# Twelve projection products of a tile: from three in each of four slots to four in each of three slots

**Profiler page.** One profiled execution on the slowest core, in us unless ns is written; L12 is line 12 of the kernel. 1 busy time (PEld: TensorE's weight loads), 2 busy tenths in 40 slices (PEclk: granted clock), 3 DMA queues, 4 the chain that ended last, 5 costly groups with the idle time before them and its releaser, 6 DMA issues.

```text
span 1697.7 us, 27617 instructions
## 1 busy us (share of the span) xinstructions
PE 1617.9 (95%) x7745; PEld 1027.1 (61%) x7745; DVE 1438.4 (85%) x3464; ACT 1475.2 (87%) x3530; POOL 729.0 (43%) x651
## 2 busy tenths in 40 slices
PE   6789999999999999999999999999999999999996
PEld 5556666666656666666666656666666666666643
DVE  5888888889888898888889888898888889888784
ACT  3799898998989989898998989989898998989983
POOL 2134443444543444443444443444443444443345
PEclk9799999999999999999999999999999999999998
DMA  6434343433434334343333434344343333434310
GB/s 198 109 85 103 107 114 89 112 95 108 122 89 113 92 112 104 106 113 95 110 95 108 119 90 115 91 113 102 106 113 94 108 97 109 119 88 106 90 63 26
DMA packets 117167, 175.17 MB, mean 103 GB/s; under 512 B 30860, under 2 KB 32920, under 8 KB 117016
## 3 DMA queue, kind: packets, MB, share of 16 engines
q1 hardware_dynamic: 112536, 171.83, 37.6%
q10 hardware_dynamic: 4480, 1.58, 0.4%
HBM read 54.79 MB, written 16.78 MB: 42 GB/s over the span
## 4 chain that ended last, share of the span: by engine, by line
PE 73%; DVE 8%; SPq 5%; ACT 5%; issue 4%; DMA 3%; POOL 2%; POOLq 0%; DVEq 0%; ACTq 0%
PE ps L819 14%; PE psO L849 12%; PE ps L831 11%; PE psP L722 11%; PE psP L723 11%; PE psP L724 11%; SPq L226 4%; ACT ps L442 2%; DVE ps L605 2%; DMA out_dram<-y_tile 2%; DVE probs L619 2%; DMA y_tile<-in_x_dram 1%; DVE x_tile L526 1%; ACT probs L482 1%; PE ps L775 1%
## 5 line engine op out<-in xcount | busy, mean ns | idle before, releaser
L355 POOL TENSOR_TENSOR probs<-probs,keep_k 128x512 int32<-128x512 int32 x448 | 577.9, 1309 | 828.3 <-ACT probs L482 824.9
L605 DVE CUSTOM_DVE_ANT_0 ps<-ps,bias_q 128x512 f32<-128x512 f32 x1024 | 705.5, 692 | 189.3 <-PE ps L819 188.0
L442 ACT ACTIVATE ps<-ps,neg_max 128x512 f32<-128x512 f32 x1024 | 688.8, 673 | 114.8 <-DVE neg_max L605 103.6
L482 ACT ACTIVATE probs<-ps 128x512 f32<-128x512 f32 x1024 | 619.5, 605 | 31.6 <-PE ps L831 28.9
L819 PE MATMUL ps<-k_stack,q_stack 96*128 96x512 f32 x1024 | 454.1, 444 | 38.4 <-ACT ps L442 33.6
L831 PE MATMUL ps<-q_stack,k_stack 98*128 98x512 f32 x1024 | 411.9, 403 | 4.0 <-ACT probs L482 3.5
L619 DVE SCALAR_TENSOR_TENSOR probs<-bias_k,probs 128x512 f32<-128x512 bf16 x512 | 381.8, 747 | 4.3 <-ACT probs L482 4.3
L819 PEld LDWEIGHTS ps<-k_stack,q_stack 96*128 96x128 f32 x1024 | 193.5, 189 | 304.0 <-ACT ps L442 188.6
L849 PE MATMUL psO<-probs,v_sb 128*32 128x512 f32 x2048 | 277.8, 614 | 8.4 <-issue 3.1
L831 PEld LDWEIGHTS ps<-q_stack,k_stack 98*128 98x128 f32 x1024 | 195.0, 191 | 44.9 <-ACT probs L482 18.1
L442 ACT ACTIVATION_READ_ACCUMULATOR ps<-ps,neg_max 128x1 f32 x1024 | 217.6, 212 | 0.0
(11 more groups left out here) (76 smaller groups left out, 1934.5 us busy)
## 6 DMA issues: line engine op xcount, KB each, us to landing
q_stack<-part_hi SPq DMA_DIRECT2D x512, 64.0 KB, 2.0
k_stack<-part_hi SPq DMA_DIRECT2D x504, 64.0 KB, 2.0
x_tile<-in_x_dram SPq DMA_DIRECT2D x64, 256.0 KB, 2.9
y_tile<-in_x_dram SPq DMA_DIRECT2D x64, 256.0 KB, 2.8
adj_tile<-in_adj_dram SPq DMA_DIRECT2D x64, 256.0 KB, 3.0
q_stack<-part_lo SPq DMA_DIRECT2D x256, 64.0 KB, 2.0
k_stack<-part_lo SPq DMA_DIRECT2D x256, 64.0 KB, 2.0
out_dram<-y_tile SPq DMA_DIRECT2D x62, 256.0 KB, 2.1
```

The costliest lines, as they stand in the source:

```text
L355: nc.gpsimd.tensor_tensor(bits, bits, keep_k[:, kt // 2, :], ALU.mult).then_inc(gpsimd_masked, 1)
L442: nc.scalar.activation(item, item, ACT.Exp, scale=-1.0, bias=neg_max[:, g % 2, col:col + 1], accum_out=exp_sum[:, col:col + 1]).then_inc(e ...
L482: nc.scalar.activation(probs[:, n % P_RING, :], ps2[:, n % 2, :], ACT.Exp, scale=SCALE).then_inc(exp2_done, 1)
L605: nc.vector.tensor_tensor_reduce(bank1(("s", u)), bank1(("s", u)), bias_q[:, qt, :], -SCALE, 3.0e38, ALU.add, ALU.min, neg_max[:, g % 2, c ...
```

**Old kernel.**

| what | before |
|---|---|
| median of 3 runs | 1696.74 us (1692.03 to 1700.85) |
| profiled execution, its time and its span | 1699.71 us, 1697.7 us |
| PE busy | 1617.9 us (95%) |
| DVE busy | 1438.4 us (85%) |
| ACT busy | 1475.2 us (87%) |
| POOL busy | 729.0 us (43%) |
| PE's share of the chain that ended last | 73% (DVE 8%, ACT 5%, issue 4%) |
| granted clock of TensorE, mean | 0.987 |

**Task.**

```python
h = jnp.maximum(_layernorm(x, axis=-1), 0.0)
q, k, v = heads(h @ Wq + bq), heads(h @ Wk + bk), heads(h @ Wv + bv)
scores = jnp.einsum('bhqd,bhkd->bhqk', q, k) * scale
scores = jnp.where(mask[:, None] == 0, -jnp.inf, scores)
attn = jax.nn.softmax(scores, axis=-1)
out = jnp.einsum('bhqk,bhkd->bhqd', attn, v)      # heads are put side by side again
x = x + out @ Wo + bo
```

**Modification.** The twelve products of a tile, in the same order, are issued four each in the slots with `u % 4` of 0, 1 and 3. The slot with `u % 4 == 2`, which has the value products, gets none. The waits ahead of the products move with them: each stands before the first product of its step over the inner dimension. Number, operands and order of the products within a tile stay the same.

```diff
+PRODUCTS_AT = {0: range(0, 4), 1: range(4, 8), 3: range(8, 12)}
...
             def project(k, u):
-                T, kt = u // 4, u % 4
-                if tile_at(k, T) is None:
+                T = u // 4
+                if tile_at(k, T) is None or u % 4 not in PRODUCTS_AT:
                     return
+                for i in PRODUCTS_AT[u % 4]:
+                    product(k, T, i // 3, i % 3)
+
+            def product(k, T, kt, i):
                 kind, n, b = tile_at(k, T)
-                if kt == 0:
+                if kt == 0 and i == 0:
...
-                if k == 0 and n == 0 and kind == "v":
+                if i == 0 and k == 0 and n == 0 and kind == "v":
                     pe.wait_ge(w_lo_done["v"], kt + 1)
-                if T == 0 and kind == "o":
+                if i == 0 and T == 0 and kind == "o":
...
-                    last = three_products(acc, w_hi[kind][:, kt, rows], w_lo[kind][:, kt, rows],
-                                          hT_hi[:, kt, :], hT_lo[:, kt, :], kt)
+                    w_h, w_l, m_h, m_l = w_hi[kind][:, kt, rows], w_lo[kind][:, kt, rows], hT_hi[:, kt, :], hT_lo[:, kt, :]
...
-                if kt == NT - 1:
+                last = nc.tensor.matmul(acc, w_l if i == 2 else w_h, m_l if i == 1 else m_h,
+                                        start=(kt == 0 and i == 0), stop=(kt == NT - 1 and i == 2))
+                if kt == NT - 1 and i == 2:
                     last.then_inc(out_done if kind == "o" else qkv_done, 1)
```

More of the change, by code:

```diff
@@ L748, in project @@
                 if kind in "qk":
-                    last = three_products(acc, w_hi[kind][:, kt, rows], w_lo[kind][:, kt, rows],
-                                          hT_hi[:, kt, :], hT_lo[:, kt, :], kt)
+                    w_h, w_l, m_h, m_l = w_hi[kind][:, kt, rows], w_lo[kind][:, kt, rows], hT_hi[:, kt, :], hT_lo[:, kt, :]
                 elif kind == "v":
-                    last = three_products(acc, hT_hi[:, kt, rows], hT_lo[:, kt, rows],
-                                          w_hi["v"][:, kt, :], w_lo["v"][:, kt, :], kt)
-                else:
-                    last = three_products(acc, oT_hi[:, kt, rows], oT_lo[:, kt, rows],
-                                          w_hi["o"][:, kt, :], w_lo["o"][:, kt, :], kt)
-                if kt == NT - 1:
+                    w_h, w_l, m_h, m_l = hT_hi[:, kt, rows], hT_lo[:, kt, rows], w_hi["v"][:, kt, :], w_lo["v"][:, kt, :]
+                else:
+                    w_h, w_l, m_h, m_l = oT_hi[:, kt, rows], oT_lo[:, kt, rows], w_hi["o"][:, kt, :], w_lo["o"][:, kt, :]
+                last = nc.tensor.matmul(acc, w_l if i == 2 else w_h, m_l if i == 1 else m_h,
+                                        start=(kt == 0 and i == 0), stop=(kt == NT - 1 and i == 2))
+                if kt == NT - 1 and i == 2:
                     last.then_inc(out_done if kind == "o" else qkv_done, 1)
```

**Effect.** The edit hardly moved the run time (-0.31%).

| what | before | after |
|---|---|---|
| median of 20 runs each | 1697.31 us (1692.03 to 1705.70) | 1691.34 us (1688.76 to 1696.61) |
| ratio after to before, 95% interval | | 0.9969 (0.9957 to 0.9981) |
| profiled execution: span | 1697.7 us | 1693.6 us |

The change makes the kernel 0.31% faster, about 5 us (the medians differ by 6.0 us). The forecast was 14 us.

The account below looks back on a forecast made before the run. TensorE was taken to bound most of the kernel. Of 70 us of stalls inside, a fifth, about 0.9 us a batch or 14 us in all, was to go, giving 1683 us, 8 in 10 between 1664 and 1700.

Parts of the forecast that it names:

- A stretch that TensorE bounds gains nothing: Steady stretch, TensorE busy 33.00 of 33.00 us: products move but none go, so four slots still take 5.88 us.
- Even slots shorten the waits of both engines for each other: VectorE waits 112.1 us in 1,000 us for scores, loads 105.8 for a bank; evening slots removes part.
- 0.9 us a batch, a fifth of the stalls: Stalls inside the kernel, put at 70 us or about 4.4 a batch: 0.9 a batch goes, 14 us in all.
- the rhythm: Slot lengths: the slot with value products is about 1 us longer than its neighbours; afterwards all four take about 1.47 us.
- Where the gain lies: Stalls lie in stretches like 800 to 812 and 845 to 858 us; in the second VectorE has 1.1 of 13 to spare.
- VectorE itself limits the stretch at 800 to 812 us: There VectorE is busy 11.69 of 12 us, TensorE 11.05, so even delivery gives little.
- The other side: Slots with a transpose or last product grow 0.24 us, stalling 0.6 a batch: 1706 us; slower by over 0.5%: chance 0.11.

**Why the prediction was wrong in size and right in direction.**

**The main cause: the even split takes the cover away from the value products.** The forecast was 14 us faster; the kernel became 5 us faster, 0.9969 of its time before. A batch has 64 slots, four to a projection tile. The even split had won 0.76 us a batch by slot 15, counted from slot 63 of the block before, but gave 0.53 us back in slots 15 to 18. Before, three projection products (0.7 us) stood between a slot's scores and its value products, and in them VectorE finished its mask of the last `probs` tile. Without them TensorE waits, 0.55 us in slot 10 of one batch; idle time ahead of all value products rose from 8.4 to 16.2 us. Read from the lengths of the slots, this lost 0.49 us a batch in slot 10 and 0.24 us in slot 18. With the old three products put back in just two of the sixteen tiles, those with the value products of slots 10 and 18, that idle time was 7.8 us again and the kernel took 0.9931 of the time before: 0.38 points, or 6.4 us (2 to 11 us by the intervals), more than the even split everywhere. The batch was then 0.86 us shorter than before, close to the forecast 0.9, and the kernel 11.7 us faster. So the even split in these two tiles costs more than half of what it wins in the other fourteen.

**A smaller part: a wait in slot 15.** The other 0.29 of the 0.53 us given back lie in slot 15, where TensorE's next score waited until VectorE had emptied a bank of the layer norm's transposes. Putting the three products back did not change that. With one addition of GpSimd moved behind its rstd (the factor by which the layer norm scales a row) it was gone: slot 15 took 1.58 us with the even split and 1.34 with the old one, apart by the 0.24 us of one product. Slot 13, with the transposes of a normalised tile, took 2.07 us with either split, and with that addition moved 1.52 us with the old one and 1.76 with the even one. So before the change the old order of GpSimd cost 0.55 us in slot 13, and after it 0.31 us there and 0.29 us in slot 15: the even split moved part of that stall, and so some of its lead at slot 15 was no gain.

**Why the cover matters exactly there.** From slot 7 to slot 18 VectorE is behind: it is idle 0.48 of 21 us. What TensorE waits for VectorE there was not made up later: slots 19 to 46 took 41.59 us before and 41.49 after. Work that VectorE still owes at slot 19 costs little, as it is idle 5.6 us in those 28 slots. The three products let TensorE go on while VectorE is behind. With them back in the two tiles VectorE did 0.25 us a batch more up to slot 47 than in the changed kernel, counted from the same point of TensorE's work at slot 19, and the stretch was no longer (41.45 against 41.49 us).

Part of VectorE's lag goes with GpSimd's work beside it, as the trace suggests; no run took that work away. The mask that the value products of slot 10 wait for took 1.56 us, beside a GpSimd operation that ran from 802.60 to 803.89 us, where the same operation takes 0.69 us at other times. The Trainium skill, "SBUF — State Buffer", section "SBUF: two separate sides", says that the two engines share a port pair as an exclusive lock, and that the later one blocks until the other has finished, if VectorE reads two SBUF inputs. By that rule the trace agrees: 803.89 us and 0.69 us give 804.58 us, an estimate, and the mask ended at 804.43 us, 0.15 us earlier.

Point by point:

- *A stretch that TensorE bounds gains nothing.* Right: four slots took 5.88 us before and 5.86 us after.
- *Even slots shorten the waits of both engines for each other.* Right in direction: VectorE's wait for scores fell from 112.1 to 102.3 us in 1,000 us, the loads' wait for a bank from 105.8 to 99.9 us.
- *0.9 us a batch, a fifth of the stalls.* This is the term that was mis-sized: 0.42 us a batch were measured. It counted what the rhythm wins and put at nothing what the three products had covered. The waits listed before could not show it, since a covered wait is in no row; the timeline of slot 10 could, with the mask's end only 0.3 us ahead of the value products (805.77 and 806.04 us) and three products of 0.7 us about to be taken away in front of them.
- *Where the gain lies.* Wrong. The forecast expected it at 845 to 858 us, about slots 36 to 44, because VectorE has time to spare there; slots 35 to 46 together changed by 0.02 us (17.94 to 17.92). It came from slot 63 to slot 7 (0.58 us a batch), with VectorE idle 3.12 us before and 2.57 us after.
- *VectorE itself limits the stretch at 800 to 812 us.* Only half right. With four additions of VectorE cut from 0.68 to 0.18 us in each batch the kernel took 0.9988 (0.9973 to 1.0003) of its time with the old split and 0.9959 (0.9925 to 0.9992), beside 0.9969, with the even one. A second path was longer: GpSimd added `bo` to a residual tile, which it had waited for, ahead of the rstd that the layer norm needs. With that addition moved behind the rstd alone the changed kernel took 0.9917 of the time before, and with the four additions cut as well 0.9822; the old split took 0.9953 and 0.9876.
- *The other side: new stalls of 0.6 us a batch where slots with a transpose or a tile's last product grow.* Came in part: slot 15, which has a tile's last product, got a new stall of 0.29 us. Elsewhere the time fell, as from slot 63 to slot 7 with its two slots with a transpose.

What stays open: when the even split won 0.59 us in slots 63 to 3 alone, the profiled batches gave 0.52 us of it back by slot 15, yet the timed runs were 3.7 us (1.4 to 6.1) faster.

**What to carry to other kernels.**

Before work is moved out of the place ahead of an instruction, look at how long its inputs have been ready there: work that covers a wait can be worth as much as the wait, and no list of waits shows it. A rhythm can be evened where the engines have room, and left uneven in the few slots where the producer is behind. When cutting a fully busy engine's work changes nothing, look for a second path of about the same length or longer, and cut both: in the changed kernel the two cuts were worth 1.82 us a batch together and 0.06 and 0.79 us alone.

**What the runs showed of the hardware.**

In slots 7 to 14 operations of VectorE take longer while GpSimd runs beside them: the mask 1.56 us and not 0.69 in the changed kernel, and the normalisation of a tile 1.50 us and not 0.54 in the kernel with the even split in slots 60 to 63 and 0 to 3 alone.

The reuse of one buffer for a store and the next load makes a long chain out of two transfers: in the kernel before, the store of a 256 KB residual tile was issued at 800.82 us, the load behind it only at 804.03 us, and GpSimd used the tile at 806.59 us, 5.8 us in all.

That chain does not show in the occupancy: GpSimd is busy 43% of the span, and moving one of its operations of 1.28 us was worth 0.5% of the kernel with either split.
